# A transformer block with attention: one exponential per row of scores, and turns and value products each one step later

**Profiler page.** The page is one execution under the profiler, slowest core; times in us unless marked ns, Lnnn a source line. Parts: engine busy times, 40 slices in busy tenths (PEclk is TensorE's granted clock), DMA queues, the critical chain, the costliest instruction groups (busy, mean ns, idle before and its releaser), DMA issues. The chain is left out here.

```text
span 2837.3 us, 71587 instructions
## 1 busy us (share of the span) xinstructions
PE 2733.0 (96%) x27108; PEld 2645.3 (93%) x27108; DVE 1927.4 (68%) x4824; ACT 1555.6 (55%) x3084; POOL 1294.0 (46%) x1611
## 2 busy tenths in 40 slices
PE   6999998999999999999999998898999999999999
PEld 6999996989989999999999998898999999999999
DVE  7732224999999999999999998674444344434443
ACT  4433323989989989999999998342121111111110
POOL 3200004888888888888888885651000001000000
PEclk9999997999999999999999999999999999999999
DMA  4558776132232232232232221785111115110101
GB/s 152 196 180 253 218 230 194 37 72 50 61 71 50 61 71 50 61 72 50 61 72 50 61 55 28 234 300 204 35 51 35 48 67 216 50 33 33 50 17 51
DMA packets 274835, 274.99 MB, mean 97 GB/s; under 512 B 98240, under 2 KB 247232, under 8 KB 274432
## 3 DMA queue, kind: packets, MB, share of 16 engines
q1 hardware_dynamic: 265232, 229.99, 28.0%
q0 software_dynamic: 9328, 41.29, 4.7%
HBM read 172.36 MB, written 98.87 MB: 96 GB/s over the span
## 5 line engine op out<-in xcount | busy, mean ns | idle before, releaser
L818 PE MATMUL out_ps<-pT_hi,values 64*128 64x384 f32 x2592 | 742.6, 358 | 1.3 <-issue 0.8
L794 POOL TENSOR_TENSOR pr_o<-rel 128x384 f32<-128x384 f32 x864 | 701.3, 844 | 52.2 <-POOLq L200 29.4
L818 PE MATMUL out_ps<-pT_lo,values 64*128 64x384 f32 x2592 | 690.4, 337 | 0.0
L958 ACT ACTIVATE probs<-probs,lowest 128x768 f32<-128x768 f32 x648 | 608.7, 939 | 31.9 <-DVE lowest L912 31.9
L908 DVE TENSOR_TENSOR pT_lo<-turn_ps,pT_hi 128x768 fp32r<-128x768 f32 x648 | 617.7, 953 | 2.9 <-ACT pT_hi L939 2.8
L939 ACT ACTIVATE pT_hi<-turn_ps 128x768 fp32r<-128x768 f32 x648 | 526.1, 812 | 51.0 <-PE turn_ps L839 39.1
L809 PE MATMUL score_ps<-keys,queries 64*128 64x384 f32 x1944 | 448.8, 362 | 38.1 <-DMA values<-v_parts 25.7
L897 DVE CUSTOM_DVE_ANT_0 probs<-score_ps,pr_o 128x384 f32<-128x384 f32 x864 | 453.8, 551 | 44.7 <-PE score_ps L809 33.7
L809 PE MATMUL score_ps<-keys 64*128 64x384 f32 x1944 | 441.8, 354 | 2.3 <-DVE low L897 1.0
L818 PEld LDWEIGHTS out_ps<-pT_lo,values 64*128 64x128 f32 x2592 | 423.8, 187 | 0.0
L818 PEld LDWEIGHTS out_ps<-pT_hi,values 64*128 64x128 f32 x2592 | 421.4, 187 | 1.9 <-issue 1.9
(11 more groups left out here) (145 smaller groups left out, 5530.8 us busy)
## 6 DMA issues: line engine op xcount, KB each, us to landing
qk_parts<-qkv_parts SPq DMA_DIRECT2D x72, 384.0 KB, 2.8
ml_raw<-in_w_up SPq DMA_DIRECT2D x16, 1152.0 KB, 6.1
ml_raw<-in_w_down SPq DMA_DIRECT2D x16, 1152.0 KB, 5.4
rel_q<-qk_parts POOLq DMA_DIRECT2D x48, 288.0 KB, 4.6
v_parts<-qkv_parts SPq DMA_DIRECT2D x36, 384.0 KB, 3.3
queries<-qk_parts SPq DMA_DIRECT2D x72, 192.0 KB, 3.5
keys<-qk_parts SPq DMA_DIRECT2D x48, 288.0 KB, 6.2
keys<-qk_parts SPq DMA_DIRECT2D x72, 192.0 KB, 3.5
```

What stands on the lines that cost most here:

```text
L794: last = pool.tensor_tensor(bias[c][:, half * CH:(half + 1) * CH].rearrange("p (a h w) -> p a h w", h=BH, w=BW), rows, cols, ALU.add)
L818: last = pe.matmul(out_ps[:, r, 0:CH].rearrange("p (a c) -> p a c", a=2), values[rows, kt, :], part[rows, :, j // 2 * WIDE:(j // 2 + 1) * ...
L958: act.activation(at, at, ACT.Exp, scale=-1.0, bias=lowest[tile][:, 0:1], accum_out=sums[p2][:, qt, c:c + 1]).then_inc(exped, 1)
```

**Old kernel.**

- median of three runs: 2833.38 us
- the profiled execution: 2839.18 us, span 2837.3 us
- TensorE (PE) busy: 2733.0 us, 96%
- VectorE (DVE) busy: 1927.4 us, 68%
- ScalarE (ACT) busy: 1555.6 us, 55%
- GpSimd (POOL) busy: 1294.0 us, 46%
- mean granted TensorE clock: 0.981 of full speed
- attention's value products: first start 490.6 us, last start 1765.1 us

**Reference program.**

```python
xn = layernorm(x, ln1_g, ln1_b)
q, k, v = split(xn @ qkv_w + qkv_b)               # 12 heads of 64
attn = einsum('bqc,bkc->bqk', q * scale, k)
attn = attn + rel_h[..., :, None] + rel_w[..., None, :]   # from q and the two tables
out = einsum('bqk,bkc->bqc', softmax(attn), v)
x = x + out @ proj_w + proj_b
xn2 = layernorm(x, ln2_g, ln2_b)
return x + gelu(xn2 @ mlp_w1 + mlp_b1) @ mlp_w2 + mlp_b2
```

**Modification.** Each row of 2304 scores gets one exponential and one accumulated sum in place of three; the reduction of three partial sums on VectorE is gone. Turns run 12 steps behind the scores, and value products 14 (11 and 13 before). The copies to oT move from step 3 to step 4. The division by the sum moves from a GpSimd multiplication to the scale of ScalarE's copy of the folded halves. SyncE issues the loads of values 0 and 2 ahead of the store of an older group, and values 1 behind it.

```diff
 # sync, at the start of group gi of a head
                         load_group(g + 1, (gi + 1) % NCH, h + (gi + 1) // NCH)
-                        store(g - 2, (gi - 2) % NCH, h + (gi - 2) // NCH)
                         later = not (isinstance(h, int) and h == 0)
                         if gi == 0 and later:
                             load_values(h, 0)
-                            load_values(h, 1)
                         if gi == 1 and later:
                             load_values(h, 2)
+                        store(g - 2, (gi - 2) % NCH, h + (gi - 2) // NCH)
+                        if gi == 0 and later:
+                            load_values(h, 1)
 # gpsimd
-                    pool.wait_ge(inverted, 2 * g - 2)
...
-                    pool.tensor_tensor(o[p][:, :, :], halves[:, 0, :, :], halves[:, 1, :, :], ALU.add).then_inc(summed, 1)
-                    pool.wait_ge(summed, g - 1)
-                    pool.tensor_tensor(o[p][:, :, :], o[p][:, :, :],
-                                       rinv[p][:, :].unsqueeze(2).to_broadcast([P, 3, HD]), ALU.mult).then_inc(normed, 1)
+                    pool.tensor_tensor(o[p][:, :, :], halves[:, 0, :, :], halves[:, 1, :, :], ALU.add).then_inc(normed, 1)
 # tensor
-                    turn, product, more = earlier(g, p, s, 11), earlier(g, p, s, 13), not none(g)
+                    turn, product, more = earlier(g, p, s, 12), earlier(g, p, s, 14), not none(g)
                     folds = s in (5, 6, 7) and not none(g - 2)
                     if turn or folds:
-                        wait(pe, lo_done, min(9 * g + s - 12, 9 * GROUPS))
+                        wait(pe, lo_done, min(9 * g + s - 13, 9 * GROUPS))
...
-                        if turn[2] % 3 == 0:
-                            pe.wait_ge(exped, 9 * turn[0] + 6 + turn[2] // 3 + 1)
+                        if turn[2] == 0:
+                            pe.wait_ge(exped, 3 * turn[0] + 3)
 # vector
-                    if s == 4 and not none(g - 1):
-                        v.wait_ge(exped, 9 * g)
-                        v.tensor_reduce(total[1 - p][:, :], sums[1 - p][:, :, :], axis=AX.X,
-                                        op=ALU.add).then_inc(inverted, 1)
                     if s == 5 and not none(g - 1):
-                        v.wait_ge(inverted, 2 * g - 1)
-                        if not none(g - 3):
-                            v.wait_ge(normed, g - 2)
+                        v.wait_ge(exped, 3 * g)
+                        wait(v, halved, 3 * (g - 2))
                         v.reciprocal(rinv[1 - p][:, :], total[1 - p][:, :]).then_inc(inverted, 1)
 # scalar
                     if s in (5, 6, 7) and not none(g - 2):
                         act.wait_ge(folded, 3 * (g - 2) + s - 4)
-                        wait(act, summed, g - 2)
-                        act.activation(halves[:, :, s - 5, :], turn_banks(g, s)[:, :, CH:CH + HD], ACT.Copy).then_inc(halved, 1)
-                    if s == 3 and not none(g - 2):
+                        wait(act, normed, g - 2)
+                        act.wait_ge(inverted, g - 1)
+                        act.activation(halves[:, :, s - 5, :], turn_banks(g, s)[:, :, CH:CH + HD], ACT.Copy,
+                                       scale=rinv[p][:, s - 5:s - 4]).then_inc(halved, 1)
+                    if s == 4 and not none(g - 2):
                         act.wait_ge(multiplied, 9 * (g - 1))
                         wait(act, folded, 3 * (g - 3))
                         for a in range(2):
...
-                        at = probs[tile][:, c * KEYS:(c + 1) * KEYS]
-                        act.activation(at, at, ACT.Exp, scale=-1.0, bias=lowest[tile][:, 0:1],
-                                       accum_out=sums[p2][:, qt, c:c + 1]).then_inc(exped, 1)
+                        if s2 % 3 == 0:
+                            qt = s2 // 3
+                            tile = 3 * p2 + qt
+                            act.wait_ge(lowered, 3 * g2 + qt + 1)
+                            act.activation(probs[tile][:, :], probs[tile][:, :], ACT.Exp, scale=-1.0, bias=lowest[tile][:, 0:1],
+                                           accum_out=total[p2][:, qt:qt + 1]).then_inc(exped, 1)
```

More of the change, by code:

```diff
@@ L651, in phase_attention @@
         lowest = [n_.sb(f"lowest{i}", [P, 1]) for i in range(6)]
-        sums = [n_.sb(f"sums{i}", [P, 3, 3]) for i in range(2)]
         total = [n_.sb(f"total{i}", [P, 3]) for i in range(2)]
@@ L674, in phase_attention @@
         multiplied, oT_done, folded = n_.sem("at_multiplied"), n_.sem("at_oT_done"), n_.sem("at_folded")
-        inverted, halved, summed, normed = (n_.sem(f"at_{s}") for s in ("inverted", "halved", "summed", "normed"))
+        inverted, halved, normed = (n_.sem(f"at_{s}") for s in ("inverted", "halved", "normed"))
         rows_in = n_.sem("at_rows_in")
@@ L767, in _, with join @@
             def _(pool):
-                def weigh(g, p):
+                def join(g, p):
                     pool.wait_ge(halved, 3 * (g - 1))
-                    pool.wait_ge(inverted, 2 * g - 2)
                     if not none(g - 4):
                         pool.wait_ge(o_out[p], 16 * ((g - 2) // 2))
-                    pool.tensor_tensor(o[p][:, :, :], halves[:, 0, :, :], halves[:, 1, :, :], ALU.add).then_inc(summed, 1)
-                    pool.wait_ge(summed, g - 1)
-                    pool.tensor_tensor(o[p][:, :, :], o[p][:, :, :],
-                                       rinv[p][:, :].unsqueeze(2).to_broadcast([P, 3, HD]), ALU.mult).then_inc(normed, 1)
+                    pool.tensor_tensor(o[p][:, :, :], halves[:, 0, :, :], halves[:, 1, :, :], ALU.add).then_inc(normed, 1)
                 def step(g, p, s):
@@ L781, in step @@
                     if s == 8 and not none(g - 2):
-                        weigh(g, p)
+                        join(g, p)
                 def add_terms(g, p, s):
@@ L901, in step @@
                                 accum_out=low[tile][:, 2 * c + j:2 * c + j + 1]).then_inc(added[j], 1)
-                    turn = earlier(g, p, s, 11)
+                    turn = earlier(g, p, s, 12)
                     if turn:
@@ L953, in step @@
                         g2, p2, s2 = exp
-                        qt, c = s2 // 3, s2 % 3
-                        tile = 3 * p2 + qt
-                        act.wait_ge(lowered, 3 * g2 + qt + 1)
-                        at = probs[tile][:, c * KEYS:(c + 1) * KEYS]
-                        act.activation(at, at, ACT.Exp, scale=-1.0, bias=lowest[tile][:, 0:1],
-                                       accum_out=sums[p2][:, qt, c:c + 1]).then_inc(exped, 1)
+                        if s2 % 3 == 0:
[4 more added lines that the diff above has]
+                                           accum_out=total[p2][:, qt:qt + 1]).then_inc(exped, 1)
                     if isinstance(g, int) and g == GROUPS and s >= 3:
```

**Estimate beforehand.** TensorE and VectorE, almost without a gap in attention, were taken to bound the kernel. 144 us at the fold plus some 20 for the other exponentials, less 11 and 26, gave about +125 us: 2955 us, range 2875 to 3020.

**After the run.** Change in run time: +7.4%.

The kernel became slower: 3042.49 us, median of four runs (3037.22 to 3047.25), against 2831.67 us before (four runs, 2829.54 to 2840.37). The ratio is 1.0738, 95% interval 1.0707 to 1.0769, so about +211 us. The profiled execution spans 3044.0 us.

The account below looks back on a forecast made before the run.

Parts of the forecast that it names:

- TensorE and VectorE both without slack: Attention: both run almost without a gap; with one PSUM buffer for scores, whatever stops TensorE moves VectorE's next addition too.
- the wait of the fold: First fold, step 5: waits 2.0 us for oT, late behind step 3's exponential; 144 us over 72 groups.
- The floor of 1.0 us: First fold right behind the last value product: TensorE stands about 1.0 us per group; with this alone, +35 us.
- The exponential was taken as 2.4 us with its readout: ScalarE in attention: one exponential of 2304 scores, estimated at 2.4 us including its readout.
- little of its time is fixed: ScalarE's exponential of 768, 0.94 us: little of it fixed cost, judged from a 768 copy of 0.81 us.
- some 20 us for the other two: The group's other two exponentials: each makes a pT_hi copy late for VectorE by 0.4 us or less; some 20 us.
- The removals: Attention: TensorE's waits for values, 25.7 us, and VectorE's sum of partial totals, about 11 us, both go.
- TensorE's waits for values: TensorE in attention: these waits are removed, a gain of 25.7 us, counted as 26 in the sum.
- VectorE's sum at 11 us: VectorE in attention: the sum of partial totals goes, 0.15 us in each of 72 groups, about 11 us.
- ScalarE's saved time: ScalarE in attention: saves the fixed costs of six exponentials per group, but was not the limit; alone gives nothing.

**Why the prediction had the side and most of the mechanism, but too small a loss.**

**The main cause.** The change cost 211 us (2832 to 3042 us) because two things it brought stop engines that had no slack, and each makes the other worse. First, the last value product of a group moved from step 3 to step 4 while the first fold (the first of three products that turn oT back) stayed at the head of step 5, so nothing is left for TensorE to do while ScalarE copies the product to oT (0.87 us). Second, one exponential of 2304 scores holds ScalarE for 2.2 us and makes the copies behind it late, for VectorE and for that same oT. With three exponentials again and all else changed the kernel took 2876.4 us; with one exponential and the folds one step later 2901.1 us; with both put right 2806.1 us. From there the fold's place alone costs 70 us, the long exponential alone 95 us, and the two together another 71 us. Against them stands a gain of 25 us, from the earlier loads of values: made alone in the kernel before, they gave 2804.4 us.

**Right: TensorE and VectorE both without slack.** The prediction held that with one PSUM buffer for scores a stop of TensorE moves VectorE too. In the changed kernel the stop of 1.82 us is followed by 1.64 us without scores for VectorE. Over attention VectorE's waits rose from 38.2 to 248.2 us, which is the whole loss.

**Right: the wait of the fold.** It was worked out as 2.0 us per group, 144 us in all, by following one late exponential through pT_hi and oT. The trace has 1.82 us, 130.3 us in all, and VectorE loses 1.94 us there (0.30 us for pT_hi, then 1.64 us for scores), which is 140 us for 72 groups. The floor of 1.0 us for a fold right behind the product is also there: 1.05 us with three exponentials, and 70 us in all. The exponential was taken as 2.4 us with its readout. It lasts 2.22 us and its readout 0.18 us, but the two overlap, and the next copy starts 2.22 us after the exponential did; that is the 0.18 us between 2.0 and 1.82. That little of its time is fixed could not be read from one copy of 768, as the prediction did. The two durations show it: three times 0.939 us less 2.223 us is 0.59 us for two instructions saved, about 0.30 us each.

Nearly the same figures follow from the Trainium skill, page "ScalarE: Activation LUTs", section "Rules for kernel authors": about 0.3 us per activation and 0.83 ns per element, an estimate of 0.94 us for 768 and 2.21 us for 2304. The trace agrees, with 0.939 and 2.223 us.

**Wrong: the step "some 20 us for the other two" exponentials.** This is the term that was mis-sized. The prediction took each of the two to make pT_hi late by 0.4 us or less, and then priced both together at less than 0.3 us per group. In the changed kernel VectorE waits 0.31 us behind one and 0.59 us behind the other, together 0.90 us or 65 us for 72 groups. The larger wait stands where ScalarE has to copy a folded half (0.36 us) as well before VectorE may go on, and VectorE had no slack to take up either. The run with the folds one step later bears this out: there the long exponentials, all three, cost 95 us, and VectorE waits 0.57 and 0.30 us behind these two, and 0.30 us for pT_hi and 0.30 us for scores behind the one of step 3. Together that is 1.47 us; less the 0.07 to 0.15 us of the sum that is saved, times 72, it is 95 to 101 us.

**Missing: the clock.** The prediction had no term for TensorE's clock, and gave no reason for that. The changed kernel's attention ran at a mean granted clock of 0.96, against 0.99 before and 1.00 both with the folds later and with three exponentials. In the changed kernel's trace 25 of the 71 distances from group to group hold a fall to the lower level of 1.2 GHz, and every one of the falls begins within 1.6 us of the end of a stop of 1.7 to 1.8 us before the fold. These 25 groups took 21.3 to 22.6 us, 21.83 us on average, where an undisturbed one took 20.15 us: 1.68 us times 25 is about 42 us. This is more than half of the extra 71 us. By subtraction the rest, about 30 us, is oT's lateness. The other groups have the same stop and no fall; what decides between them is not shown here. The Trainium skill, page "TensorE: Matmul & The Clock Gate", section "A second HAM failure mode: psum-queue depth-cycling", tells of a kernel in which TensorE is idle for short spells between groups of matmuls often enough that the clock swings between its levels. The trace agrees in so far as each of the 25 falls stands right behind such a stop, and with stops of 1.05 us there was none between 500 and 1700 us. The kernel before had falls too, five in attention and 24 us in all, at its waits for values of 1.7 to 3.9 us.

**The sum again.** With what was measured in place of the prediction's terms, 140 us at the fold, 65 us for the other two exponentials and 42 us for the clock, less 5 to 11 us for the sum and 25 us for the loads, come to 211 to 217 us; 211 us were measured. The prediction had 144, 20 and nothing, less 11 and 26: 127 us.

**The removals.** TensorE's waits for values were put at 26 us, all on the path: with the loads alone moved the kernel gained 25 us. In those 25 us is also what the five falls of the clock had cost, so how much the waits alone were worth stays open. VectorE's sum at 11 us was not tried by itself; its 0.15 us are partly overlapped, as in the kernel with both put right the next addition starts 0.07 us after it, so 5 us are as likely. ScalarE's saved time gave nothing by itself: its busy time fell from 1555.6 to 1469.9 us, and with the folds out of the way the kernel with the single exponential was still 95 us slower than with three.

**What the rest of the change does.** Later turns and products, the scaled copies (0.36 us each, 0.28 before) and the work taken off GpSimd are all in the kernel that took 2806.1 us (0.9910 of the time before), within the noise of the 2804.4 us (0.9906) that the loads give alone. They neither cost nor bring anything that these runs can show.

**What to carry to other kernels.**

When a lag in a pipeline is raised, look for every consumer at a fixed step behind the delayed producer: here it was one fold, and what had hidden a copy of 0.87 us was gone. A larger instruction saves fixed cost but holds its engine for all of its length; before merging, compare that length with the slack of what is queued behind it, and add up every such place, since an engine without slack pays each 0.3 us in full. The Trainium skill, page "Perfetto Trace Analysis", section "Optimizing Scalar/DVE Operations", says that larger operations can improve throughput if the engine is saturated, and that where it is not, but causes bubbles on other engines, breaking instructions up may allow work to be completed sooner. The trace agrees: ScalarE was busy for 872.30 of 1200 us of attention, and three short exponentials in place of the long one were worth 166 us in the changed kernel and 95 us with the folds moved.

**What the runs showed of the hardware.**

With a stop of TensorE of 1.82 us in every 20 us its clock fell to the lower level behind about one stop in three (mean 0.96 over 1200 us of attention); with one of 1.05 us in every 18 us it stayed at 1.00 over the same stretch. Each fall made its group 1.1 to 2.4 us longer, so a stop of 1.82 us that the clock followed cost about twice its own length.
